# A two-layer graph kernel: source scores by one transpose, a flag read before the last stores, and side work moved between engines

## The chip, the cores and the metric

The kernel runs on all 8 cores of one Trainium2 chip. Each core takes two of the 16 graphs (a "batch" below is one graph: batch 1 is `b = 0`, batch 2 is `b = 1`), and the cores do not talk to each other. The metric is the device time of the slowest core, in microseconds. Engines: TensorE (PE, with its weight loads PEld), VectorE (DVE), ScalarE (ACT), GpSimd (POOL) and SyncE (SP), which issues the transfers.

## What is computed

For each graph of N = 1024 nodes with D = 256 features, H = 4 heads of F = 64:

```python
# layer 0: gated similarity, masked by edge type, sigmoid, aggregate, residual, norm
e   = leaky((x * a0) @ x.T)                 # one type of edge occurs: adj is 0 or 1
x1  = layernorm(x + sigmoid(where(adj == 1, e, -big)) @ x + bias)
# layer 1: graph attention
Wh  = x1 @ W                                # [N, H, F]
e   = leaky(e_src[:, None] + e_dst[None])   # e_src = Wh.a_src, e_dst = Wh.a_dst
out = layernorm(x1 + elu(softmax(where(A > 0, e, -1e9)) @ Wh))
```

The data are float32. Products run in float16 as high and low parts.

## The kernel before, in words

The nodes stand in RT = 8 tiles of 128. Five instruction streams, one for each engine, are written out by hand and meet at semaphores, so an instruction waits for whatever stands ahead of it on its engine. `over_batches` runs `main` for each batch; `main` calls `prepare_next` for pieces of the next batch and `finish_last` for pieces of the one before. `later(b)` is batch 2, `closing(b)` is the last batch, here batch 2 too.

Stages of a batch, in order:

- **Scores.** `score(t)` makes row tile t of the symmetric scores in PSUM. ACT (`squash`) takes two Tanh of it, DVE (`leak`) the larger of the two. In batch 1 DVE then adds 1 (L1244) and ACT copies to float16 (L662). In batch 2 ACT does the addition, in two passes (`high_alpha`, L659 and L660). POOL makes the low part (`split_alpha`, L515), TensorE transposes both (`turn`), DVE multiplies by the mask (`mask_own` L1253, `mask_turned` L1306).
- **Mask.** `edge` is the adjacency in float16. In batch 2 DVE builds tiles 0 to 3 (L1218) and ACT tiles 4 to 7 (`late_edge`, L672), each after the last step of the batch before that read it (`step_used`).
- **Sums.** `add_up(t)` is 24 products (L1018) and one for the bias (L1022), whose operands `bias_rows` and `twos` stand on 33 partitions. DVE adds x and takes the statistics (`take_sum`, L1316, L1319), POOL the inverse root (`scale_rows`, L521, L523), DVE normalises (L1328).
- **Values.** For each tile t: `turn_x1` transposes x1 (L1032), ACT copies the high part (L766), DVE makes the low part (`split_x1`, L1334), and `value(t)` on TensorE makes x1 @ W with the 8 score columns beside it (L1052, 264 columns). Six more products with a stationary operand of 4 columns (L1047) make the source scores once more as rows; ACT (`rows_part`, L771) and DVE (`split_rows`, L1341) put them into `src_rows`. ACT takes `sd` (L779) and `values` (L781) out of PSUM.
- **Peaks.** A short chain over DVE and TensorE (L1408 to L1418, L1098, L1102, L1493 to L1499) makes bounds for the exponentials. `spread(h)` copies a head's source scores to all partitions by two products of 512 columns (L1086).
- **Heads.** 32 steps (h, t): ACT `lift` (L823), DVE `make_step` (L1433), TensorE 32 products (L1133, L1137). DVE reads each head's result out with `take_head` (L1487, L1490).
- **Closing**, batch 2 alone: of heads 0 to 2 POOL does the division (L580) and, after an Exp and a Relu on ACT (L805, L808), an addition (L562); then DVE `add_closing` (L1606). Head 3 is done by DVE. `close` does the last normalisation, SP stores four quarters (L442).

Checks of the input's range run on ACT (`check_adj` L723, one for each of 8 tiles of a batch, and `check_x` L712). If any is exceeded, a flag is set and a second program, `general_path`, does the work again. Its own block begins when all engines have left the first; each engine reads the flag there and jumps over the rest. `L2054` and `L1658` are where the two begin.

## Time and profile before

| | |
|---|---|
| time, 3 runs | 251.82 us median (251.7 to 252.17) |
| profiled execution: its time | 251.89 us |
| profiled execution: its span, slowest core | 250.1 us (the other cores 249.3 to 250.0) |
| PE, PEld | busy 214.1 us (86%), 178.3 us (71%) |
| DVE | busy 200.1 us (80%) |
| ACT | busy 186.1 us (74%) |
| POOL | busy 66.6 us (27%) |
| mean granted TensorE clock | 0.961 to 0.971 of full speed over the cores |

The time is 1.8 us above the span: it has what lies before the first and behind the last instruction. A share of busy time is a mean over stages that have different limits, so the rows below are read stage by stage. In batch 1 the values stage lies at 57.9 to 69.7 us, the heads at 78 to 127.5 us; batch 2 has its values stage at 166 to 177 us, its heads at 182 to 231 us, the closing at 231.6 to 243 us. PE records are modelled at their ends: the distance from one start to the next says more than a length.

### The profile page before, as it was taken

What the parts mean: (1) busy time and instruction counts of PE and PEld (TensorE: products, weight loads), DVE (VectorE), ACT (ScalarE), POOL (GpSimd) and SP (SyncE); (2) the same over time, 40 slices, a digit from 0 to 9 for tenths busy, and PEclk for the clock granted to TensorE, in tenths of its full rate; (3) what the DMA queues carried; (4) which work ended last, traced back from release to release, by engine and by line L of the source; (5) the groups of instructions that cost most, each with busy time, mean ns of one, the idle gap of its engine ahead of it and who ended that gap; (6) DMA issues with size and microseconds to landing.
All of it is one profiled execution on the core that took longest, in us unless ns stands there. A gap on an engine that the chain in (4) does not pass through costs nothing.

```text
span 250.1 us, 7413 instructions; the slowest of 8 cores (249.3 to 250.1 us)
## 1 busy us (share of the span) xinstructions
PE 214.1 (86%) x3052; PEld 178.3 (71%) x3052; DVE 200.1 (80%) x461; ACT 186.1 (74%) x287; POOL 66.6 (27%) x94
## 2 busy tenths in 40 slices
PE   8696999999998989997979879999999999798000
PEld 8354678886636989997867658777679999798000
DVE  2896689866679999999969599986699999986950
ACT  2779999773867998976699976858689999682130
POOL 6323354464000000000053785632000020506030
PEclk9998899999999999999999999999999999999755
DMA  5999204002994000000000000020200000000031
GB/s 119 285 307 312 75 4 143 30 0 85 275 301 184 3 3 3 3 3 3 5 3 0 0 3 0 3 85 0 86 3 4 3 3 3 3 4 3 0 130 45
DMA packets 7521, 15.75 MB, mean 63 GB/s; under 512 B 795, under 2 KB 3132, under 8 KB 7228
## 3 DMA queue, kind: packets, MB, share of 16 engines
q1 hardware_dynamic: 7340, 15.24, 19.8%
q8 instruction: 25, 0.41, 0.7%
q14 instruction: 12, 0.10, 0.1%
q10 hardware_dynamic: 144, 0.00, 0.0%
HBM read 13.15 MB, written 2.10 MB: 61 GB/s over the span
## 4 chain that ended last, share of the span: by engine, by line
PE 38%; DVE 22%; issue 12%; ACT 8%; DVEq 7%; POOL 4%; DMA 2%; ACTq 2%; POOLq 1%; SPq 0%
PE ps L1133 13%; PE ps L1018 8%; PE ps L1137 5%; PE ps L1052 4%; DVE weights L1433 4%; PE ps L978 3%; DMA x_cols<-in_xT_halves 2%; PE ps L1047 2%; DVEq L1318 2%; DVE weights L1428 1%; DVE gated_lo L1259 1%; ACT edge L672 1%; ACT alpha L823 1%; DVE edge_rhs L1460 1%; PE ps L1032 1%
## 5 line engine op out<-in xcount | busy, mean ns | idle before, releaser
L1133 PE MATMUL ps<-step_rhs,weights 128*128 128x130 f16 x1024 | 82.8, 219 | 4.8 <-DVE weights L1433 4.6
L1133 PEld LDWEIGHTS ps<-step_rhs,weights 128*128 128x128 f16 x1024 | 63.5, 97 | 6.9 <-DVE weights L1433 3.4
L1137 PE MATMUL ps<-edge_rhs,edge 128*128 128x65 f16 x768 | 67.2, 193 | 0.0
L823 ACT ACTIVATE alpha<-weights,dst_steep 128x1024 bf16<-128x1024 f32 x58 | 62.6, 1138 | 6.2 <-DVE weights L1433 5.4
L1137 PEld LDWEIGHTS ps<-edge_rhs,edge 128*128 128x128 f16 x768 | 58.9, 97 | 0.0
L1018 PE MATMUL ps<-x_parts,weights 128*128 128x256 f16 x384 | 45.3, 275 | 2.3 <-DVE x_rows L1316 2.3
L1018 PEld LDWEIGHTS ps<-x_parts,weights 128*128 128x128 f16 x384 | 37.3, 99 | 7.2 <-issue 2.6
L515 POOL TENSOR_TENSOR values<-alpha,values 128x896 f16<-128x896 f32 (+7 forms) x15 | 19.2, 1279 | 86.1 <-ACT alpha L660 72.0
L1433 DVE TENSOR_TENSOR weights<-alpha,edge 128x1024 f16<-128x1024 bf16 x58 | 39.4, 700 | 0.6 <-ACT alpha L823 0.6
L580 POOL TENSOR_TENSOR prod_full<-prod_full,inv_sum 128x512 f32<-128x512 f32 x4 | 5.3, 1335 | 49.9 <-DVE inv_sum L1557 49.9
L723 ACT ACTIVATE step_rhs<-adj_cols,minus_one 128x1024 f16<-128x1024 int32 x16 | 18.2, 1141 | 0.4
L1253 DVE TENSOR_TENSOR weights<-values,edge 128x2048 f16<-128x2048 f16 (+7 forms) x16 | 12.9, 808 | 3.2 <-POOL values L515 2.0
L1241 DVE TENSOR_TENSOR alpha<-alpha,ps 128x896 f32<-128x896 f32 (+7 forms) x15 | 10.8, 717 | 4.0 <-ACT ps L646 4.0
L978 PE MATMUL ps<-cols_hi,gated_hi 128*128 128x512 f16 (+3 forms) x44 | 10.8, 327 | 3.3 <-DVE alpha L1244 2.0
L1052 PE MATMUL ps<-W_hi,x_parts 128*128 128x264 f16 x64 | 12.6, 279 | 0.0
L645 ACT ACTIVATE alpha<-ps 128x896 f32<-128x896 f32 (+7 forms) x15 | 9.2, 613 | 4.1 <-DVE weights L1433 3.1
L978 PE MATMUL ps<-cols_hi,gated_lo 128*128 128x512 f16 (+3 forms) x44 | 11.2, 337 | 0.8 <-DVE gated_lo L1259 0.8
L978 PE MATMUL ps<-cols_lo,gated_hi 128*128 128x512 f16 (+3 forms) x44 | 11.0, 333 | 0.6 <-DVE cols_lo L1272 0.6
L1306 DVE TENSOR_TENSOR weights<-ps,edge 128x1792 f16<-128x1792 f16 (+6 forms) x14 | 9.5, 682 | 1.4 <-PE ps L997 1.3
L997 PE MATMUL ps<-ident_half,values 128*128 128x128 f16 x112 | 8.6, 220 | 2.3 <-POOL values L515 2.2
L946 PE MATMUL ps<-ones 128*128 128x128 f32 x56 | 9.5, 339 | 1.1 <-DVE ones L1152 1.1
L523 POOL TENSOR_TENSOR rstd<-var,minus_half 128x1 f32<-128x1 f32 x16 | 9.7, 608 | 2.6 <-issue 0.5
(194 smaller groups left out, 404.6 us busy)
## 6 DMA issues: line engine op xcount, KB each, us to landing
adj_cols<-in_adjT SPq DMA_DIRECT2D x9, 512.0 KB, 11.9
adj_cols<-in_adjT_halves SPq DMA_DIRECT2D x6, 512.0 KB, 13.2
x_cols<-in_xT_halves SPq DMA_DIRECT2D x4, 512.0 KB, 6.1
x_rows<-in_x_tiles SPq DMA_DIRECT2D x2, 1024.0 KB, 12.5
out<-prod_leak SPq DMA_DIRECT2D x2, 512.0 KB, 3.0
out<-x_rows SPq DMA_DIRECT2D x4, 256.0 KB, 2.5
adj_cols<-in_adjT_halves SPq DMA_DIRECT2D x2, 256.0 KB, 11.4
W_ext<-in_W SPq DMA_DIRECT2D x1, 256.0 KB, 14.4
```

The lines of the kernel that those rows point to most:

```text
L515: nc.gpsimd.tensor_tensor(alpha_parts[:, t % 2, 1, 0:width], alpha[:, t % 2, 0:width], alpha_parts[:, t % 2, 0, 0:width], ALU.subtract).th ...
L523: nc.gpsimd.tensor_tensor(rstd[:, t:t + 1], var[:, t:t + 1], minus_half[:, t:t + 1], ALU.pow).then_inc(rstd_ready, 1)
L723: nc.scalar.activation(unused[:, 0:N], adj_cols[:, t, :], ACT.Relu, bias=minus_one[:], accum_out=seen[:, t:t + 1]).then_inc(adj_checked, 1)
L823: nc.scalar.activation(above[:, k % RING, :], src_all[:, h, :], ACT.Relu, bias=dst_steep[:, t, h:h + 1], scale=STEEP).then_inc(above_ready, 1)
L978: last = nc.tensor.matmul(dst, lhs[:, c, own], rhs[:, c, cut], start=(n == 0), stop=(n == len(terms) - 1))
L1018: nc.tensor.matmul(total, weight_parts[:, w, j, t * P:(t + 1) * P], x_parts[:, r, j, :], start=(n == 0), stop=False)
L1052: last = nc.tensor.matmul(ps[:, 4 + t % 2, 0:DX], cols[:, t, c, :], w[:, c, :], start=(n == 0), stop=(n == len(terms) - 1))
L1133: last = nc.tensor.matmul(bank[:, at:at + 2 * F1], step[:, n % STEPS, own], step_rhs[:, part, j, h, :], start=(h >= 1 and i % 3 == 0 and j ...
L1137: last = nc.tensor.matmul(bank[:, at + F1:at + 2 * F1], edge[:, j, own], edge_rhs[:, part, j, h, :], start=False, stop=(j == RT - 1 and pa ...
L1241: last = nc.vector.tensor_tensor(own, own, score_banks(t)[:, 0:width], ALU.max)
L1253: last = nc.vector.tensor_tensor(weight_parts[:, :, t, t * P:N], alpha_parts[:, t % 2, :, 0:width], edge[:, t:t + 1, t * P:N].to_broadcast ...
L1433: nc.vector.tensor_tensor(step[:, n % STEPS, :], above[:, k % RING, :], edge[:, n % RT, :], ALU.min).then_inc(step_ready, 1)
```

## The change

1. `src_rows` is made by one transpose. The six L1047 products per tile, `rows_part` and the four `split_rows` go. In their place: after the values, TensorE transposes the 32 source columns of `sd` (a [128, 32] block), ACT copies the result as the high part, DVE makes the low part. `spread(h)` becomes 8 products of 128 columns with one column of `pick`, broadcast, as the stationary operand.
2. `bias_rows` and `twos` stand on 128 partitions.
3. The wait for the last stores moves behind the flag's read, into the second block.
4. Batch 2's masks: POOL builds tiles 4 and 5, ACT tiles 6 and 7.
5. In batch 2 DVE adds the 1 for t = 0, 1, so ACT has one pass there.
6. ACT's checks move: in batch 2 tiles 0 and 1 at t = 6, 7, tiles 2 to 5 behind the loop, 6 and 7 in the values stage; in batch 1 tile 6 ahead of the third x1 tile, tile 7 in the heads (step 28).
7. POOL's second `cols_lo` of the next batch comes ahead of `scale_rows(7)`; one of DVE's `gated_lo` comes behind `split_x1(7)`.
8. Closing: POOL divides and adds heads 0 and 1 alone, each addition right behind its division; DVE does head 2 behind the last step, and `add_closing(1)` is moved there.

```diff
-        bias_rows = sb("bias_rows", [33, D], F16)
-        twos = sb("twos", [33, P], F16)
+        bias_rows = sb("bias_rows", [P, D], F16)
+        twos = sb("twos", [P, P], F16)
...
# SP
             store_closing()
-            sp.wait_ge(stored, (B - 1) * 32 + len(CLOSING_STORES) * 16)
...
+            sp.wait_ge(fast_stored, stores_counted(B))       # second block, behind the flag's read
...
# POOL
                 elif part == 3:
+                    if later(b):
+                        for t in POOL_EDGES:
+                            early_edge(b, t)
                     split_alpha(b, 0)
+            def early_edge(b, t):
+                pool.wait_ge(adj_in[t], b * 16)
+                pool.wait_ge(step_used, b * (H * RT) - RT + t + 1)
+                nc.gpsimd.tensor_scalar(edge[:, t, :], adj_cols[:, t, :], 1.0, None, ALU.is_equal).then_inc(pool_edges, 1)
...
+                    if t == 7:
+                        prepare_next(1)
                     scale_rows(b, t)
...
                 if closing(b):
-                    for h in range(H - 1):
+                    for h in range(H - 2):
                         divide(b, h)
-                        if h >= 1:
-                            add_relu(h - 1)
-                    add_relu(H - 2)
+                        add_relu(h)
# ACT
-                if later(b):
+                if not adds_one(b, t):                       # adds_one: b == 0 or t < 2
                     nc.scalar.activation(high, own, ACT.Identity, bias=ones[:, 0:1])
                     nc.scalar.activation(own, own, ACT.Identity, bias=ones[:, 0:1]).then_inc(alpha_high, 1)
...
                     elif closing(b):
-                        check_adj(t - 4)
+                        if t >= 6:
+                            check_adj(t - 6)
...
-                for t in range(RT - 4, RT - 2):
+                for t in range(2 if closing(b) else RT - 4, RT - 2):
                     check_adj(t)
...
+                    if t == 2:
+                        check_adj(RT - 2)
                     if t < RT:
                         x1_part(t)
-                    if t == RT + 1:
-                        rows_part(PAIRS - 1)
                     if t >= 2:
                         take_values(t - 2)
-                    if t in (4, 6):
-                        check_adj(RT - 4 + t // 2)
-                    if t % 2 and 3 <= t < RT + 1:
-                        rows_part((t - 3) // 2)
+                    if closing(b) and t == 4:
+                        check_adj(RT - 1)
+                high_rows()
...
+                    if not closing(b) and n == 28:
+                        check_adj(RT - 1, x1_hi.rearrange('p t c q -> p (t c q)'))
# PE
-                    for n, (cols, w, c) in enumerate(terms):
-                        last = nc.tensor.matmul(row_ps(t // 2)[:, t % 2 * P:(t % 2 + 1) * P], w[:, c, D:D + H], cols[:, t, c, :],
-                                                start=(n == 0), stop=(n == len(terms) - 1))
...
-                    for half in range(2):
-                        last = nc.tensor.matmul(ps[:, SRC_BANK + half, :], head_pick[:, h, :], src_rows[:, half * HN:(half + 1) * HN],
+                    for t in range(RT):
+                        last = nc.tensor.matmul(banks(SRC_BANK, 2)[:, t * P:(t + 1) * P],
+                                                pick[:, t * H + h:t * H + h + 1].to_broadcast([2 * NODE_ROWS, P]), src_rows[:],
                                                 start=True, stop=True)
...
                 fill(0, 4)
+                pe.wait_ge(sd_ready, (b + 1) * RT)
+                nc.tensor.transpose(sd_turned, sd[:, 0].rearrange("p t h -> p (t h)"), ident[:]).then_inc(src_turned, 1)
                 pe.wait_ge(peaks_ready, b + 1)
# DVE
-                if b == 0:
+                if adds_one(b, t):
                     dve.drain()
                     last = nc.vector.tensor_scalar(own, own, 1.0, None, ALU.add)
...
+                split_x1(6)
                 prepare_next(0)
-                split_rows(1)
-                split_x1(6)
                 finish_last(("normalise", RT // 2 + 2))
                 split_x1(7)
+                prepare_next(6)                              # gated_low(1, first half)
...
+                def split_rows():
+                    dve.wait_ge(rows_high, b + 1)
+                    nc.vector.tensor_tensor(src_rows[NODE_ROWS:2 * NODE_ROWS], sd_turned, src_rows[0:NODE_ROWS], ALU.subtract
+                                            ).then_inc(rows_split, 1)
...
-                    if h >= 1 and t == 5:
+                    if h >= 1 and t == 5 and not (closing(b) and h == H - 1):
                         invert(b, h - 1)
-                    if closing(b) and h >= 2 and t == 6:
-                        add_closing(h - 2)
+                    if closing(b) and h == 2 and t == 6:
+                        add_closing(0)
+                if closing(b):
+                    invert(b, H - 2)
+                    finish_closing(H - 2)
+                    add_closing(1)
```

`finish_closing(h)` is an elementwise max-and-add, a wait for ACT's Exp, and a min-and-add, each on [128, 8, 64]. `close` calls it for head 3 in place of three instructions of the same shape.

## Rows read from the trace of the kernel before

**Rows 1.** Stages: us, then each engine's busy time (x instructions), PEclk, DMA share
```profile
57.90:69.70 11.80, 11.23 (x109) 8.01 (x109) 8.47 (x16) 8.34 (x28) 2.91 (x3) 1.00 0.72 218
143.00:163.00 20.00, 18.15 (x167) 14.71 (x166) 18.92 (x57) 15.05 (x29) 14.13 (x24) 1.00 0.01 2
166.00:177.00 11.00, 11.00 (x109) 7.99 (x109) 7.12 (x20) 8.18 (x28) 2.47 (x6) 1.00 0.14 48
```
**Rows 2.** Timeline of PE, batch 2, one tile of the values (start, us)
```profile
167.75 0.27 PE L1047 MATMUL ps<-x_parts,W_hi 128*4 128x128 f16 x2
168.18 0.40 PE L1052 MATMUL ps<-W_hi,x_parts 128*128 128x264 f16 x2
168.87 0.38 PE L1032 MATMUL ps<-ident,x_rows 128*128 128x128 f32 x2
...
169.17 0.09 PEld L1047 LDWEIGHTS ps<-x_parts,W_hi 128*4 128x4 f16 x2 [0.17 <-issue]
```
**Rows 3.** Timeline, batch 1, the last normalisation of x1
```profile
60.24 2.13 POOL L474 TENSOR_TENSOR cols_lo<-x_cols,cols_hi 128x1024 f16<-128x1024 f32 x1
60.31 2.21 DVE L1328 TENSOR_SCALAR x_rows<-x_rows,moments,rstd 128x256 f32<-128x256 f32 x1 [0.44 <-POOL rstd L523]
```
**Rows 4.** Timeline of PE, batch 2, the bias product between two sums
```profile
156.67 2.78 PE L1018 MATMUL ps<-x_parts,weights 128*128 128x256 f16 x24
159.39 0.28 PE L1022 MATMUL ps<-bias_rows,twos 33*128 33x256 f16 x1
159.60 2.79 PE L1018 MATMUL ps<-x_parts,weights 128*128 128x256 f16 x24
```
**Rows 5.** Timeline of ACT, batch 2, from the checks into the values
```profile
156.00 1.13 ACT L723 ACTIVATE step_rhs<-adj_cols,minus_one 128x1024 f16<-128x1024 int32 x1
...
157.31 1.15 ACT L723 ACTIVATE step_rhs<-adj_cols,minus_one 128x1024 f16<-128x1024 int32 x1
...
163.01 0.66 ACT L766 ACTIVATE x_parts<-ps 128x256 f16<-128x256 f32 x2 [1.05 <-PE ps L1032]
...
166.43 0.38 ACT L766 ACTIVATE x_parts<-ps 128x256 f16<-128x256 f32 x1 [0.80 <-PE ps L1032]
```
**Rows 6.** Timeline, batch 2, the end of the values and the source rows
```profile
177.01 1.05 PE L946 MATMUL ps<-ones 128*128 128x128 f32 x8
...
178.09 0.41 DVE L1341 SCALAR_TENSOR_TENSOR src_rows<-ps,src_rows 4x256 f16<-4x256 f32 x1
```
**Rows 7.** Timeline, opening of batch 2: DVE, ACT and POOL
```profile
123.47 1.22 DVE L1241 TENSOR_TENSOR alpha<-alpha,ps 128x1024 f32<-128x1024 f32 x1
...
127.70 0.76 DVE L1487 TENSOR_TENSOR boosted<-ps,exp_src 128x390 f32<-128x390 f32 x2 [1.76 <-PE ps L1137]
...
129.62 2.94 ACT L672 ACTIVATE edge<-adj_cols 128x1024 f16<-128x1024 int32 x3
132.47 0.79 ACT L645 ACTIVATE alpha<-ps 128x768 f32<-128x768 f32 x1
...
126.99 2.12 POOL L515 TENSOR_TENSOR values<-alpha,values 128x1024 f16<-128x1024 f32 x1 [64.63 <-ACT alpha L660]
```
**Rows 8.** Groups by form: POOL's nearest prices, us and mean ns
```profile
L572 POOL TENSOR_TENSOR rstd<-var,minus_half 128x4 f32<-128x4 f32 x2 | 2.1, 1047 | 0.3
L461 POOL TENSOR_SCALAR_AFFINE_SELECT head_pick<-head_pick 32x512 f16<-32x512 f16 x2 | 1.2, 625 | 0.4 <-issue 0.4
```
**Rows 9.** Timeline of DVE, batch 2, the last step of the heads
```profile
227.55 0.69 DVE L1606 SCALAR_TENSOR_TENSOR x_rows<-x_cols,x_rows 128x512 f32<-128x512 f32 x1 [2.26 <-POOL x_rows L562]
228.16 1.58 DVE L1433 TENSOR_TENSOR weights<-alpha,edge 128x1024 f16<-128x1024 bf16 x1
229.84 1.65 DVE L1545 BATCH_NORM_STATS2 closing_stats<-x_rows 128x6 f32<-128x128 f32 x8
```
**Rows 10.** Waits of SP's queue: us, times, longest
```profile
SPq L1658 <- PEq L1658: 3.6, 1, 3.6
...
SPq L78 <- DMA out<-x_rows: 2.2, 1, 2.2
```

More of the change, by code:

```diff
@@ L29, with stores_counted, fast_path @@
 NEG_INF = -1e9
-def fast_path(nc, x_tiles, xT_halves, adjT, adjT_halves, gates, bias, W, WT_tiles, a_tiles, a_src, out, flag_sb):
+CLOSING_STORES = 4
+def stores_counted(batches):
+    return (batches - 1) * 32 + CLOSING_STORES * 16
+def fast_path(nc, x_tiles, xT_halves, adjT, adjT_halves, gates, bias, W, WT_tiles, a_tiles, a_src, out, flag_sb, stored):
     B, _, RT, D = x_tiles.shape
@@ L60, in fast_path @@
     LATE_EDGES = tuple(range(RT // 2, RT))
+    POOL_EDGES = LATE_EDGES[:2]
+    ADDED_BY_VECTOR = 2
     SCALE = 64.0
@@ L215, in score_banks @@
             return banks(6 if t == 0 else 2 * ((t + 1) % 2), 2)
[L217 to L227 removed]
+        NODE_ROWS = RT * H
+        sd_turned = ps[0:NODE_ROWS, 2, 0:P]
+        CLOSING_STEP = RT // CLOSING_STORES
         SRC_BANK = 4
@@ L358, in later, with adds_one, late_edges_of, late_edges_until @@
             return b >= 1
+        def adds_one(b, t):
+            return b == 0 or t < ADDED_BY_VECTOR
+        def late_edges_of(b):
+            return LATE_EDGES[len(POOL_EDGES):] if later(b) else LATE_EDGES
+        def late_edges_until(b):
+            return sum(len(late_edges_of(done)) for done in range(b))
         def nothing(*_):
@@ L434, in store_closing @@
             def store_closing():
-                for t0 in CLOSING_STORES:
+                for t0 in range(0, RT, CLOSING_STEP):
                     cut = slice(t0, t0 + CLOSING_STEP)
@@ L458, in _ @@
             for part in range(2):
+                own = slice(NODE_ROWS * part, NODE_ROWS * (part + 1))
                 pool.drain()
-                block_of = head_pick[32 * part:32 * part + 32]
-                nc.gpsimd.affine_select(out=block_of, in_=block_of, compare_op=ALU.not_equal, fill=1.0,
-                                        base=0, pattern=[[-1, H], [0, P]], channel_multiplier=1)
+                nc.gpsimd.tensor_copy(pick[own], ident_half[own, own])
             pool.drain()
-            nc.gpsimd.memset(a_wide[:], 0.0)
-            nc.gpsimd.memset(src_rows[:], 0.0).then_inc(pool_consts, 1)
+            nc.gpsimd.memset(a_wide[:], 0.0).then_inc(pool_consts, 1)
             pool.wait_ge(consts_made, 1)
@@ L733, in main @@
                     if later(b) and t == 2:
-                        for late in LATE_EDGES[1:]:
+                        for late in late_edges_of(b)[1:]:
                             late_edge(b, late)
@@ L778, in take_values @@
                     product = ps[:, 4 + t % 2, :]
-                    nc.scalar.activation(sd[:, t], product[:, D:DX].rearrange("p (s h) -> p s h", s=2), ACT.Copy, scale=1 / SCALE
+                    nc.scalar.activation(sd[:, :, t, :], product[:, D:DX].rearrange("p (s h) -> p s h", s=2), ACT.Copy, scale=1 / SCALE
                                          ).then_inc(sd_ready, 1)
@@ L1274, in prepare @@
                     dve.wait_ge(gated_high, b * 2 + part + 1)
-                    for c in range(KT) if b == 0 or part == 0 else (0,):
+                    for c in range(KT) if b == 0 else (0,):
                         last = gated_low(c, cut)
-                    if b == 0 or part == 0:
+                    if b == 0:
                         last.then_inc(gated_split, 1)
+                elif part == 6:
+                    gated_low(1, slice(0, HN)).then_inc(gated_split, 1)
                 elif part == 4:
@@ L1393, in main @@
                 split_x1(3)
-                split_rows(0)
                 split_x1(4)
@@ L1520, in main @@
                         prepare_next(5)
-                    if n == RT + 1:
+                    if n == (RT + 1 if closing(b) else H * RT - 1):
                         for at in (slice(0, CHECK_AT[3]), slice(CHECK_AT[8], CHECKS)):
@@ L1557, in invert @@
                 last = nc.vector.reciprocal(inv_sum[:, :, h], inv_sum[:, :, h])
-                if closing(b) and h < H - 1:
+                if closing(b) and h < H - 2:
                     last.then_inc(closing_inverted, 1)
@@ L1646, in _, with general_path @@
             nc.vector.tensor_copy(flag_sb[:], ps[0:1, 0, 0:1])
-def general_path(nc, x, xT, adj, gates, bias, W, a_src, a_dst, out, flag_sb):
+def general_path(nc, x, xT, adj, gates, bias, W, a_src, a_dst, out, flag_sb, fast_stored):
     B, N, D = x.shape
```

96 lines of the change are left out of this document (40 added, 56 removed).

## The prediction

> **What bounds the kernel now.** The page comes first: no engine is busy all the time (TensorE 86%), so there is no single bound, and the stretches have to be read one by one. Busy time by stage [rows 1] shows three things. In batch 2's values stage (166 to 177 us) TensorE works 11.00 of 11.00 us, so this stage is as long as its products. In batch 1's the same products take 11.8 us, with 0.57 us in which TensorE is idle. In the sums of batch 2 (143 to 163 us) it is DVE that is full, 18.92 of 20 us; what makes TensorE faster there buys little. Then the timeline of TensorE says what the 11 us are made of [rows 2, 4], that of ACT where it has room [rows 5], and the timeline of the opening and of the last step what DVE and POOL do to each other [rows 3, 7, 9]. Last, SP's waits give the end of the program [rows 10].
>
> **Part 1, the six small products per tile.** From one L1047 to the L1052 behind it: 168.18 - 167.75 = 0.43 us. Behind the transposes of the next tile there is another loss: 168.87 to 169.17 is 0.30 us for two transposes, and the weight load of the small product sits idle 0.17 us [rows 2]. The six 264-column products take 168.87 - 168.18 = 0.69 us for the six, so 0.115 us each, and two 128-column transposes should start 0.11 us apart, as one can read from the 0.38 us that two take with one's 0.27 us (0.22 for two). A tile's period falls from 1.42 to 0.69 + 0.22 = 0.91 us; where a tile has no transpose beside it (the last two) from 1.21 to 0.69. The stage has 6 + 2 tiles: 6 x 0.51 + 2 x 0.52 = 4.1 us per batch, if nothing else comes last.
>
> In batch 1 the stage also loses time to DVE's normalisation of tile 7: 2.21 us in place of some 0.4, because POOL's `cols_lo` runs at 60.24 to 62.37 [rows 3]. Moved ahead of `scale_rows(7)`, that POOL instruction falls into the time in which TensorE is at `add_up(7)` and DVE's next work is not due. TensorE's idle 0.57 us goes. Working down the chain (TensorE turns tile t, ACT copies 0.38, DVE subtracts 0.4, then the product), only tile 3 waits, 0.4 us, since DVE has `take_sum(7)` in front. So batch 1 gains 4.1 + 0.6 - 0.4 = 4.3; one check less in the stage leaves ACT free (8.34 of 11.8 us before [rows 1]). I take 4.4. Bounds: 2.5 (ACT or DVE at a period of 1.1 us) to 4.9.
>
> Batch 2 is different, and here the moved checks cost. A check takes 157.31 - 156.00 = 1.31 us [rows 5]. Before, ACT had checks 3, 4, 5 behind 156.0 us; now it has 1 to 5 there, and check 6 ahead of the third x1 copy: three more. It had 1.05 us of idle time at 163.0 and 0.80 at 166.4 [rows 5]. The third x1 copy goes from 166.43 to 166.43 + 3 x 1.31 - 1.85 = 168.5 us. From there ACT sets the pace: three tiles at 0.91 (2.7, partly beside TensorE's), check 7 (1.3), copy and subtraction of tile 5 (0.85), values 5 to 7 (2.3): 175.4 to 175.6 against 177.0. Gain 1.5; bounds 0 and 3.6 (the checks hidden).
>
> The new chain at the end of the values: TensorE can turn `sd` only behind the four fill products that start at 177.01 [rows 6], so at 177.95; the turn (0.3, an estimate from the two that take 0.38 [rows 2]), ACT's copy (0.27) and DVE's subtraction end at some 178.8. The `split_rows` that it replaces ended at 178.50 [rows 6]. DVE is late by 0.3 us, and with it the peaks; in batch 1, where `score_next` stands in front, by the same. Cost 2 x 0.3 = 0.6; bounds 0 and 1.2. `spread` as 8 x 128 columns instead of 2 x 512 has the same columns; I take 0.
>
> **Part 2, the bias on 128 partitions.** The 24 products of a sum run at 0.107 us each (2.78 us for 24 with the last one's 0.28: (2.78 - 0.28) / 23 = 0.109). The bias product starts 2.72 us after the first, where 24 x 0.109 = 2.61, and what follows starts 0.21 later and not 0.11 [rows 4]. The step in and out of the 33-row shape thus costs 0.1 + 0.1 = 0.21 us, sixteen times. With all 128 rows it is a product like the others. It counts where TensorE is last: six sums of batch 1 (t = 2 to 7, in whose stretch TensorE has no wait for DVE longer than this), 1.2 us; almost none in batch 2, where DVE is full [rows 1]. I take 1.2; bounds 0 (the shape is not the reason) and 2.4.
>
> **Part 3, the flag.** Behind the last store's issue SP waits 2.2 us for it to land, and only then the second block begins, in which SP waits 3.6 us for TensorE to get there [rows 10]. With the wait behind the flag's read, 2.2 lies beside the 3.6: gain 2.2; bounds 0 (what follows waits for the transfer engines) and 2.2.
>
> **Parts 4 and 5, opening of batch 2.** ACT loses two `edge` tiles (2.94 / 3 each, 1.96) and two additions (2.1): 4 us less before 132.47 [rows 7]. But the scores of tile 2 that it needs there come from TensorE, which waits for DVE's `take_head(3)` (127.70) and for POOL's low part; they are ready 0.35 us before 132.47, so at most that is gained. On the other side DVE has two more additions (bounded above by its own instructions of the same widths beside them, 1.22 and 1.09 us; with one input I take 0.7 and 0.6), in the 1.76 us for which it sat idle before 127.70 [rows 7]. POOL has two mask tiles ahead of its low part. No row has this instruction on POOL. Nearest rows: a select with a compare, 512 elements, 0.625 us, so 1.25 for 1024; a power on 4 elements 1.05, so up to 0.26 per element [rows 8]. I take 1.25, the form nearest to it. The first tile can start when step 28 is done. A step is 16 products of 130 and 16 of 65 columns, 1.4 us by the rate of rows 4; step 31 ends just before DVE reads it at 127.70 [rows 7], so step 28 some 4.2 us earlier, at 123.4 us; the second at 124.8; the low part at 126.6 or 127.3 instead of 126.99 [rows 7]. Sum for the opening: between +0.35 gained and the rival below; I take a loss of 0.3.
>
> **Part 8, closing.** Behind step 30, which ends at 227.55 - 2.26 = 225.29, DVE sits 2.26 us for POOL's additions; then its last step takes 1.58 us instead of some 0.7 (POOL's next addition is in its way), and the eight statistics (1.65) stand in front of `take_head(3)`, which starts at 231.6 [rows 9]. Afterwards head 2's `invert`, 0.7, is gone from between steps 29 and 30, so step 31 ends where step 30 did, at 225.3; then head 2's division (1.3 with its reciprocal), `finish_closing` (1.4, two of 0.69) and `add_closing(1)` (0.6) to 228.8; statistics to 230.45; `take_head(3)` at 230.6, a little behind TensorE's end, which at 1.4 us a step without the wait comes more than 1 us sooner too. Gain 1.0. In `close` three instructions become two in a row, 0.35 less. Together 1.4; bounds 0.5 and 2.5.
>
> **Sum.** 4.4 + 1.5 - 0.6 + 1.2 + 2.2 - 0.3 + 1.4 = 9.8 us. Against the profiled execution's own 251.89 that is 242.1; it lies 0.07 above the runs' median, so 242.0 us. The other moved checks cost nothing: batch 1's tile 7 stands at step 28 of the heads, where ACT afterwards is idle until batch 2's scores (a run with no cover would pay 1.3); DVE's moved `gated_lo` is covered by the wait for the last `sd`.
>
> **Rivals.**
>
> *DVE and POOL in each other's way.* DVE's additions at 124.7 and 126.5 us meet POOL's second mask tile and its low part (2.12 us). Rows 3 show what a meeting costs: the one that comes second stands until the other has ended, 1.8 us for a DVE instruction of 0.4. If POOL is first both times, DVE is at `take_head(3)` 2.8 us late and TensorE's scores with it; less the 0.35 of room, 2.5 us: 244.5 us. For: the times are within 0.1 us of each other, by my own working. Against: DVE's addition follows directly on its own instruction. Chance 0.2. The Trainium skill, SBUF — State Buffer, on who interferes with whom, says that whichever of the two issues first holds the shared pair for its whole instruction and the other fully blocks; rows 3 agree, with 2.21 us against POOL's 2.13.
>
> *The values stage of batch 1 is not TensorE's.* With a period of 1.1 us set by ACT or DVE and nothing left of the bias, batch 1 gains 3 and not 5.6: 244.6 us. For: DVE has 8.47 us of work in it, and `take_sum(7)` comes late. Against: its share falls with the four `split_rows`. Chance 0.13.
>
> *The flag's move does nothing.* If the jump over the second program waits for transfers that now meet the stores, the 2.2 us come back: 244.2 us. Chance 0.1.
>
> *POOL's compare is slow (slower than before).* Place: the two mask tiles ahead of `split_alpha(0)`. Price d each: the low part starts at 123.4 + 2d instead of 126.99, and everything behind it. It eats the other 10.1 us when 2d - 3.6 > 10.1, from d = 6.9 us on. At ten times the select's rate, 12.5 us each, the loss is 21.4: 263 us. For: the power's 0.26 us per element [rows 8] shows that POOL has operations of that kind. Against: a select, which also compares, is fast. Chance 0.04. The Trainium skill, GPSIMD Engine Reference, on elementwise work and its side-by-side cycle accounting, gives about 12 cycles per element for branching that depends on the data, which by its 1.2 GHz would be 10.2 us a tile as an estimate, and 258 us in all; no row here shows such a branch.
>
> **How the numbers follow.** Forecast 0.51, with its own range 240.4 to 243.6; the rivals as above; 0.02 that the parts cancel to within 0.2% of the time (0.5 us, about what a measurement of this kernel tells from no change). The range takes in the first three rivals with their spread: 240.0 to 246.0. Faster 0.94, same 0.02, slower 0.04.
>
> **What would show it.** Part 1: no L1047, and PE starts of L1052 0.91 us apart per tile in batch 1. Part 2: the product behind L1022 follows after 0.11 us. Batch 2: ACT without idle time from 156 us to the sixth x1 copy. Part 3: SP's wait for the stores overlaps the wait in the second block. Opening: POOL's compare near 1.25 us, DVE's `take_head(3)` directly behind TensorE. Closing: no wait of DVE for L562, `take_head(3)` about 1 us earlier. I am wrong if the values stage of batch 1 stays over 9 us, if the mask tiles take more than 2 us, or if the tail behind the last store is as long as before.

## The result and the profile after

| | before | after |
|---|---|---|
| time | 252.0 us median (251.7 to 252.44, 4 runs) | 249.31 us median (248.82 to 249.41, 4 runs) |
| ratio to before | | 0.9888, interval 0.9867 to 0.9909 |
| profiled execution's span, slowest core | 250.1 us | 247.0 us |

The change gains 2.7 us. The forecast was 9.8 us, the range 240.0 to 246.0: the direction was right, the size was not, and the time lies outside the range. To see where the rest went, both profiles are cut at the same events (start of the first or last such row of the timeline). The first three columns are of the slowest core, the fourth is the change of the median over the eight cores, and the last is what the forecast's terms make of the stretch:

| stretch, us | before | after | change | change, median core | forecast |
|---|---|---|---|---|---|
| start to the last head product of batch 1 | 127.25 | 121.14 | -6.1 | -5.6 | -5.3 |
| to the first sum product of batch 2 (the opening) | 6.97 | 12.01 | +5.0 | +3.9 | +0.3 |
| to the last bias product (the sums) | 31.53 | 32.40 | +0.9 | +1.1 | 0 |
| to the last product of the values | 11.04 | 10.40 | -0.6 | -0.6 | -1.5 |
| to the first head product | 10.77 | 11.09 | +0.3 | +0.3 | +0.3 |
| to the last `take_head` | 44.06 | 43.46 | -0.6 | -0.6 | -1.0 |
| to the flag's cast | 10.24 | 9.92 | -0.3 | -0.3 | -0.4 |
| to the end of the span | 8.24 | 6.58 | -1.7 | -1.6 | -2.2 |
| sum | 250.10 | 247.00 | -3.1 | -3.4 | -9.8 |

Batch 1 gave what was forecast, then the opening of batch 2 gave back 3.9 us on most cores and 5.0 on the slowest. First the part that went right. Timeline of TensorE in batch 1's values; it answers to [rows 2], which are of batch 2:

```profile
56.70 0.39 PE L1063 MATMUL ps<-W_hi,x_parts 128*128 128x264 f16 x2
...
57.59 0.39 PE L1063 MATMUL ps<-W_hi,x_parts 128*128 128x264 f16 x2
...
58.77 0.39 PE L1063 MATMUL ps<-W_hi,x_parts 128*128 128x264 f16 x2
...
63.66 0.39 PE L1063 MATMUL ps<-W_hi,x_parts 128*128 128x264 f16 x2
```

There is no product with four columns any more, and the first of them to the last takes 6.96 us, where the stage, counted from its first four-column product, took 11.23. The period is 0.89 us where nothing waits and 1.18 for two tiles (57.59 to 58.77 is the first). Now the opening of batch 2, POOL, then DVE and TensorE; it answers to [rows 7]:

```profile
117.47 5.65 POOL L520 TENSOR_SCALAR edge<-adj_cols 128x1024 f16<-128x1024 int32 x2 [58.69 <-PE ps L1151]
123.09 3.96 POOL L533 TENSOR_TENSOR values<-alpha,values 128x1024 f16<-128x1024 f32 x2
125.31 2.82 DVE L1267 TENSOR_TENSOR weights<-values,edge 128x2048 f16<-128x2048 f16 x1 [1.69 <-POOL values L533]
121.25 0.23 PE L1151 MATMUL ps<-edge_rhs,edge 128*128 128x65 f16 x2
125.27 1.67 PE L1015 MATMUL ps<-ident_half,values 128*128 128x128 f16 x14 [3.79 <-POOL values L533]
126.73 1.06 PE L996 MATMUL ps<-cols_hi,gated_hi 128*128 128x512 f16 x2
130.82 0.81 ACT L661 ACTIVATE alpha<-ps 128x768 f32<-128x768 f32 x1 [7.02 <-PE ps L996]
```

The two mask tiles take 2.8 us each, not 1.25. The low part starts 1.95 us behind TensorE's last step of batch 1 (121.14), where before it started ahead of it (126.99 against 127.25). TensorE waits 3.79 us for it, and what stands behind runs slowly: two 512-column products take 1.06 us, before the change 0.59. Stages of the opening, in the columns of [rows 1], where the last busy time, with its count, is POOL's and the number behind it the granted clock:

```profile
113.00:121.00 8.00, 8.00 (x148) 6.90 (x146) 7.77 (x14) 5.42 (x7) 3.53 (x2) 1.00 0.04 13
121.30:125.30 4.00, 0.21 (x6) 0.09 (x3) 2.09 (x5) 2.12 (x3) 4.00 (x3) 0.87 0.00 0
125.30:130.60 5.30, 5.30 (x27) 3.27 (x28) 4.21 (x4) 0.00 (x0) 2.81 (x2) 0.50 0.00 0
```

From 125.3 to 130.6 us the granted clock is 0.50, the 1.2 GHz level, behind 4 us in which TensorE was busy for 0.21. ACT has nothing to do there at all (0.00): it waits 7.02 us for these scores.

That is core 6, the slowest. The other seven have the same two mask tiles (2.9 and 2.8 us each) and the same late low part, but they spend half as long at the lower level, and their opening takes 10.6 to 10.9 us. Core 0, then core 6, over the same stretch:

```profile
122.00:133.00 11.00, 8.53 (x67) 5.78 (x68) 7.23 (x11) 4.96 (x6) 5.32 (x4) 0.84 0.01 1
122.00:133.00 11.00, 7.73 (x48) 4.83 (x49) 6.37 (x9) 3.98 (x5) 6.11 (x4) 0.69 0.00 0
```

The mean clock there is 0.84 on the seven and 0.69 on core 6. So 5.0 us is the worst case, and 3.9 us (10.84 less 6.96, the medians) is what a run that cures the opening can be expected to gain.

The second loss is in the sums. DVE and POOL of the changed kernel at 142 to 150 us:

```profile
143.54 1.18 POOL L533 TENSOR_TENSOR values<-alpha,values 128x512 f16<-128x512 f32 x1 [0.51 <-ACT alpha L676]
143.64 1.37 DVE L1604 SCALAR_TENSOR_TENSOR prod_leak<-x_parts,prod_leak 128x256 f32<-128x256 f32 x1
147.39 1.17 POOL L607 TENSOR_TENSOR prod_leak<-prod_full,x_rows 128x512 f32<-128x512 f32 x1
147.46 1.65 DVE L1267 TENSOR_TENSOR weights<-values,edge 128x1024 f16<-128x1024 f16 x1
148.78 1.10 POOL L533 TENSOR_TENSOR values<-alpha,values 128x384 f16<-128x384 f32 x1 [0.22 <-ACT alpha L676]
149.03 1.13 DVE L1604 SCALAR_TENSOR_TENSOR prod_leak<-x_parts,prod_leak 128x256 f32<-128x256 f32 x1
```

Each DVE instruction begins 0.07 to 0.25 us behind one of POOL's and ends a little behind it: 1.37, 1.65 and 1.13 us, where the same shapes take 0.42, 0.69 and 0.42 when POOL is still, 2.6 us in all. Before there was one such meeting in this stretch, of 0.44 us, so 2.2 are new. The stage in the columns of [rows 1]:

```profile
143.00:150.00 7.00, 4.52 (x30) 3.52 (x31) 6.83 (x11) 2.34 (x5) 5.53 (x7) 0.76 0.00 0
```

TensorE waits for DVE here. The three long instructions are there on all eight cores, with the same lengths within 0.02 us. The mean clock of 0.76 is not the cause: on six of the cores it is 1.00 in this stretch, and their sums take 32.6 us, no less than the 32.4 of this one.

### The profile page after: what moved, and what is told of

Read it like the earlier page. It is cut to its first block, busy times and chain, and to the rows that moved or that the text cites. A ratio compares the mean times of both kernels' runs of the same rounds, so it can differ in the third digit from the quotient of the medians.

```text
span 247.0 us, 7309 instructions; the slowest of 8 cores (245.3 to 247.0 us)
## 1 busy us (share of the span) xinstructions
PE 207.2 (84%) x3006; PEld 179.2 (73%) x3006; DVE 202.0 (82%) x459; ACT 180.3 (73%) x276; POOL 67.8 (27%) x92
## 4 chain that ended last, share of the span: by engine, by line
PE 30%; DVE 21%; ACT 17%; issue 12%; DVEq 8%; POOL 4%; ACTq 3%; DMA 2%; POOLq 1%; SPq 0%
PE ps L1147 8%; PE ps L1036 7%; ACT alpha L839 6%; PE ps L996 4%; PE ps L1063 3%; ACT step_rhs L739 3%; DVE weights L1448 3%; PE ps L1151 3%; DMA x_cols<-in_xT_halves 2%; DVEq L1336 2%; POOL edge L520 2%; DVE gated_lo L1273 2%; DVEq L1547 2%; DVE weights L1267 1%; PE ps L1015 1%
## 5 line engine op out<-in xcount | busy, mean ns | idle before, releaser
L1036 PE MATMUL ps<-x_parts,weights 128*128 128x256 f16 x384 | 46.0, 278 | 3.5 <-DVE x_rows L1334 3.5
L520 POOL TENSOR_SCALAR edge<-adj_cols 128x1024 f16<-128x1024 int32 x2 | 5.7, 2836 | 58.7 <-PE ps L1151 58.7
L1267 DVE TENSOR_TENSOR weights<-values,edge 128x2048 f16<-128x2048 f16 (+7 forms) x16 | 15.5, 967 | 4.7 <-POOL values L533 3.7
L739 ACT ACTIVATE step_rhs<-adj_cols,minus_one 128x1024 f16<-128x1024 int32 x15 | 17.1, 1142 | 0.6
L661 ACT ACTIVATE alpha<-ps 128x896 f32<-128x896 f32 (+7 forms) x15 | 9.2, 614 | 10.6 <-PE ps L996 8.9
L996 PE MATMUL ps<-cols_hi,gated_hi 128*128 128x512 f16 (+3 forms) x44 | 11.9, 358 | 3.5 <-DVE alpha L1258 2.0
L596 POOL TENSOR_TENSOR prod_full<-prod_full,inv_sum 128x512 f32<-128x512 f32 x3 | 3.9, 1304 | 36.3 <-DVE inv_sum L1576 36.3
L1015 PE MATMUL ps<-ident_half,values 128*128 128x128 f16 x112 | 9.3, 231 | 4.4 <-POOL values L533 4.3
L996 PE MATMUL ps<-cols_hi,gated_lo 128*128 128x512 f16 (+3 forms) x44 | 11.9, 356 | 1.0 <-DVE gated_lo L1273 1.0
L1015 PEld LDWEIGHTS ps<-ident_half,values 128*128 128x128 f16 x112 | 7.5, 104 | 6.3 <-POOL values L533 5.7
L996 PE MATMUL ps<-cols_lo,gated_hi 128*128 128x512 f16 (+3 forms) x44 | 11.9, 355 | 0.0
```

What stands on the lines that cost most here:

```text
L739: nc.scalar.activation(unused[:, 0:N], adj_cols[:, t, :], ACT.Relu, bias=minus_one[:], accum_out=seen[:, t:t + 1]).then_inc(adj_checked, 1)
L996: last = nc.tensor.matmul(dst, lhs[:, c, own], rhs[:, c, cut], start=(n == 0), stop=(n == len(terms) - 1))
L1015: last = nc.tensor.transpose(turned_parts(t)[:, part, j * P:(j + 1) * P], alpha_parts[:, t % 2, part, (j + 1) * P:(j + 2) * P], ident_half[:])
L1036: nc.tensor.matmul(total, weight_parts[:, w, j, t * P:(t + 1) * P], x_parts[:, r, j, :], start=(n == 0), stop=False)
L1267: last = nc.vector.tensor_tensor(weight_parts[:, :, t, t * P:N], alpha_parts[:, t % 2, :, 0:width], edge[:, t:t + 1, t * P:N].to_broadcast ...
```

## Experiments

Each was timed beside the kernel before on its own chip (medians of before 252.0 to 252.35).

| kernel | us, median | ratio to before, interval |
|---|---|---|
| after | 249.31 | 0.9888 (0.9867 to 0.9909) |
| after, ScalarE builds the masks | 245.64 | 0.9747 (0.9693 to 0.9801) |
| after, low part between the mask tiles | 246.55 | 0.9785 (0.9726 to 0.9843) |
| after, TensorE busy with 26 products | 249.07 | 0.9877 (0.9822 to 0.9932) |
| after, checks in the loop | 246.03 | 0.9773 (0.9707 to 0.9840) |
| after, masks by ScalarE and checks in the loop | 242.43 | 0.9602 (0.9581 to 0.9623) |
| after, TensorE busy with 13 products | 247.53 | 0.9817 (0.9789 to 0.9844) |
| after, store wait in its old place | 250.98 | 0.9958 (0.9941 to 0.9975) |
| before, with parts 4 and 5 alone | 255.96 | 1.0152 (1.0127 to 1.0176) |
| after, bias on 33 rows | 250.12 | 0.9908 (0.9881 to 0.9935) |
| after, a copy in place of the comparison | 245.65 | 0.9724 (0.9689 to 0.9759) |
| both edits, and ScalarE adds the 1 | 242.21 | 0.9597 (0.9562 to 0.9631) |
| before, with part 8 alone | 251.39 | 0.9964 (0.9947 to 0.9982) |

### Who builds the masks

```diff
-    POOL_EDGES = LATE_EDGES[:2]
+    POOL_EDGES = ()
```

> The kernel after, but ScalarE builds all four late mask tiles of batch 2 (as before the change); VectorE still adds the 1 for t = 0, 1. Theory A (the opening of batch 2 lost its time to GpSimd's two mask tiles, 2.84 us each in front of the low part, and to the half clock behind TensorE's 4 us of idle time): the low part starts at about 119.6 instead of 123.1 us, TensorE keeps its full clock, the tanh of tile 2 starts near 125.7 instead of 130.8, and the kernel takes 244.2 us, 5 less than after. Rival B (the sums of batch 2 are as long as VectorE's work, so what the opening gives back is lost there again): 247.5 to 249.3 us, with the first sum earlier but the values stage where it was.

Measured 245.64 us, 3.7 less. In its profile the opening takes 7.13 us (12.01 after), 4.9 less, as theory A said; the low part starts at 121.48, TensorE waits 1.75 us and keeps its clock of 1.00, and ACT's tanh starts at 127.00. The sums behind it swallowed little: they take 32.8 us, 32.4 after. So A holds and B falls. That the median shows 3.7 and not 4.9 fits the other cores: their opening falls from 10.84 to 7.13 us, by 3.7, and only on the slowest core of after was it 12.01. In this kernel it is 7.13 or 7.14 on all eight.

### The price: comparison or width

```diff
-                nc.gpsimd.tensor_scalar(edge[:, t, :], adj_cols[:, t, :], 1.0, None, ALU.is_equal).then_inc(pool_edges, 1)
+                nc.gpsimd.tensor_copy(edge[:, t, :], adj_cols[:, t, :]).then_inc(pool_edges, 1)
```

> The kernel after, in which GpSimd builds its two mask tiles by a copy with conversion from int32 in place of the comparison with 1 (for masks of 0 and 1 the result is the same). If the comparison is what is dear: the copy takes about 1.3 us, the two tiles 3 us less, TensorE stays at full clock, 245 us. If width and types set the price: 2.8 us again and 249.3 us.

Measured 245.65 us. POOL in its profile, same tile, types and width:

```profile
119.45 1.06 POOL L520 CAST edge<-adj_cols 128x1024 f16<-128x1024 int32 x1 [58.64 <-PE ps L1151]
120.84 1.56 POOL L520 CAST edge<-adj_cols 128x1024 f16<-128x1024 int32 x1 [0.34 <-PE ps L1151]
122.68 4.35 POOL L533 TENSOR_TENSOR values<-alpha,values 128x1024 f16<-128x1024 f32 x2 [0.27 <-ACT values L678]
```

1.06 and 1.56 us, against 2.84 us, the mean of the two comparisons: it is this instruction that is dear, and neither the 1024 elements nor the conversion from int32. Whether the comparison makes it so, or any `tensor_scalar` on GpSimd would cost as much, no run shows. With the copy POOL is done before the low part's operand is there, the opening takes 7.13 us, and the whole loss of the opening is gone with the masks still on POOL.

### The order on POOL

```diff
                     if later(b):
-                        for t in POOL_EDGES:
-                            early_edge(b, t)
+                        early_edge(b, POOL_EDGES[0])
                     split_alpha(b, 0)
+                    if later(b):
+                        early_edge(b, POOL_EDGES[1])
```

> The kernel after, with GpSimd's order mask tile 4, low part of tile 0, mask tile 5 instead of both mask tiles first. Theory A: the low part starts at 120.4 us, 2.7 earlier, TensorE waits only 1.3 us and stays at full clock, the tanh of tile 2 starts near 125.2: 5.5 us less than after, 243.8 us. Rival B (VectorE's sums swallow it): 247.5 to 249.3 us. A variant of A in which mask tile 5 is late for VectorE's second masking (it ends at 125.4, masking could start at 124.0): 245 us.

Measured 246.55 us: better than after, 2.8 us worse than theory A said. The opening did become short, 7.36 us. What I had left out is the work behind the second tile: the low part of tile 1 starts at 126.41 and the division at 128.25, and ACT's Exp waits for that division.

```profile
128.25 1.06 POOL L597 TENSOR_TENSOR prod_full<-prod_full,inv_sum 128x512 f32<-128x512 f32 x1
129.34 1.91 ACT L891 ACTIVATE x_parts<-prod_full 128x2048 f32<-128x2048 f32 x1 [1.13 <-POOL prod_full L597]
134.11 0.82 DVE L1256 TENSOR_TENSOR alpha<-alpha,ps 128x640 f32<-128x640 f32 x1 [2.40 <-ACT ps L663]
```

```profile
143.00:150.00 7.00, 7.00 (x44) 5.19 (x43) 6.47 (x15) 2.11 (x5) 4.03 (x7) 0.61 0.01 2
```

The second fence is the stage. ACT stands 1.13 us, DVE then waits 2.40 for ACT, and the clock at 143 to 150 us is 0.61. The sums take 34.8 us on this core, the slowest, and 33.6 on the other seven, where they took 32.6 in after.

### The clock's share

```diff
                     if s == 1 and later(b):
+                        keep_busy(2, 26)        # 13 in the second kernel
                         turn(0)
```

> The kernel after, with 26 products that nobody reads on TensorE between its last step of batch 1 and its wait for the low part of tile 0 in batch 2 (extra work, the result is the same). This separates the two halves of theory A. If the half clock is part of the loss: the granted clock stays 1.00 from 121 to 133 us, the 42 turns and score products behind the wait take about 4.3 instead of 7.2 us, and the kernel takes 246.5 to 247 us. If only GpSimd's price counts (ScalarE or VectorE would be last anyway): 249.3 us.

Measured 249.07 us, no gain. The clock was 1.00, but the 26 float32 products (each is two records of the trace) took 6.0 us, not the 3.4 that I had reckoned, and ended at 128.4, 1.9 us behind the time at which TensorE started its turns after (126.5 on this profile's scale). The run decided nothing, so it was made again with half of them.

> As the kernel with a busy opening, with 13 unread products in place of 26: there they ran for 6.0 us, to 128.4, longer than the wait for the low part, so that the turns started 1.9 us later than GpSimd allowed, and what the clock gave back was lost again. With 13 they end at 125.4. If the half clock is part of the loss: granted clock 1.00 or near it behind 125.3 us, 2 to 2.6 us less than after, 247 us. If it is not: 249.3.

Measured 247.53 us, 1.8 less than after. Its stages, and then TensorE's timeline:

```profile
121.30:125.30 4.00, 3.84 (x46) 3.64 (x43) 2.77 (x5) 2.80 (x3) 4.00 (x2) 1.00 0.00 0
125.30:130.60 5.30, 4.65 (x43) 3.17 (x44) 4.38 (x5) 1.59 (x3) 3.49 (x3) 1.00 0.01 3
```

```profile
125.95 0.95 PE L1015 MATMUL ps<-ident_half,values 128*128 128x128 f16 x14 [0.81 <-POOL values L533]
126.74 0.59 PE L996 MATMUL ps<-cols_hi,gated_hi 128*128 128x512 f16 x2
```

Useless products, which end before the low part is there, make the kernel faster: the opening takes 9.17 us instead of 12.01. It is 9.17 to 9.19 on all eight cores. So 2.2 us of the loss (9.17 against 6.97) are that POOL's low part is later, and the rest is the half clock: 1.7 us on most cores (10.84 against 9.17), about the 1.8 that the time shows, and 2.8 on the slowest.

### The checks

```diff
                     elif closing(b):
-                        if t >= 6:
-                            check_adj(t - 6)
+                        check_adj(t - 4)
...
-                for t in range(2 if closing(b) else RT - 4, RT - 2):
+                for t in range(RT - 4, RT - 2):
```

> The kernel after, with ScalarE's checks of batch 2 for tiles 0 to 3 back at t = 4 to 7 of the loop (6 and 7 stay in the values stage). Theory C (without the checks at t = 4, 5 ScalarE's high parts and GpSimd's low parts come earlier, into VectorE's chain, which then stands behind GpSimd three times, 2.2 us, between 143 and 151 us; and two checks more stand ahead of the third x1 copy): 2.2 us back in the sums and up to 2 in the values stage, 246 us. Rival (the checks' place does not matter, since ScalarE has room): 249.3 us.

Measured 246.03 us, 3.3 less. The sums take 30.4 us (32.4 after), the values behind them 8.8 (10.4). ACT, POOL and DVE in its profile, and then the stage:

```profile
140.92 1.13 ACT L739 ACTIVATE step_rhs<-adj_cols,minus_one 128x1024 f16<-128x1024 int32 x1
143.68 1.16 POOL L533 TENSOR_TENSOR values<-alpha,values 128x512 f16<-128x512 f32 x1 [1.06 <-ACT alpha L676]
143.23 0.41 DVE L1603 SCALAR_TENSOR_TENSOR prod_leak<-x_parts,prod_leak 128x256 f32<-128x256 f32 x1
146.10 0.69 DVE L1266 TENSOR_TENSOR weights<-values,edge 128x1024 f16<-128x1024 f16 x1
```

```profile
142.50:149.50 7.00, 5.38 (x53) 4.89 (x54) 6.67 (x18) 5.93 (x12) 5.73 (x8) 1.00 0.01 2
```

A check of 1.3 us on ACT holds ACT's high part back, with it POOL's low part, and DVE's two instructions get through at 0.41 and 0.69 us. The clock stays at 1.00.

The masks are still on POOL here, and one core of this profile, core 2, shows the opening without the clock's part. TensorE waits 3.78 us for the low part, as long as in after, but keeps its full clock:

```profile
121.50:125.40 3.90, 0.19 (x5) 0.06 (x2) 2.10 (x5) 2.12 (x3) 3.90 (x3) 1.00 0.00 0
125.40:130.60 5.20, 5.13 (x51) 3.65 (x52) 4.86 (x5) 2.08 (x3) 2.91 (x3) 1.00 0.00 0
```

Its opening takes 9.16 us, beside 10.7 to 10.9 on six cores and 11.60 on the slowest. That is the 9.17 of the kernel with 13 unread products, without any product added. It also shows that the same wait does not cost the same each time.

### Both together

> The kernel after with both edits: ScalarE builds all four late mask tiles of batch 2, and its checks of tiles 0 to 3 stand at t = 4 to 7. If theories A and C name two separate losses, the two gains (3.7 and 3.3 us) add up: 242.3 us. If both edits free the same time, about 245 us. At 242 us nearly all of the forecast of 242.0 is recovered by undoing parts 4 and 6 of the change.

Measured 242.43 us, 6.9 less than after: 3.7 and 3.3 add up. They are two separate losses.

### The masks alone

Parts 4 and 5 put into the kernel before, everything else as it was.

> The kernel before with parts 4 and 5 of the change alone: GpSimd builds mask tiles 4 and 5 of batch 2 in front of the low part, VectorE adds the 1 for t = 0, 1. Theory A: the low part starts 2.2 us later against the end of batch 1's heads than before, TensorE waits 4 us and falls to half clock, and the first sum comes 5 us later than before in the same terms: slower than before by 3 to 5 us, 255 to 257. Rival B (VectorE's sums swallow it): within 1 us of before, 252 to 253.

Measured 255.96 us, 3.6 slower than before, 3.8 by the ratio. POOL there: `L525 ... x2` 5.53 us from 123.29, the low part at 128.78. On the slowest core the granted clock is 0.52 from 131 to 136.5 us, and the opening takes 11.65 us instead of 6.97; on six of the eight it takes 10.6 to 10.7, 3.8 more than before, which is the loss in the time. The loss needs nothing of the rest of the change.

### Who adds the 1

```diff
     POOL_EDGES = ()
-    ADDED_BY_VECTOR = 2
+    ADDED_BY_VECTOR = 0
```

> The kernel with both edits (ScalarE builds the masks, checks in the loop), and ScalarE adds the 1 for t = 0, 1 too, as before the change. ScalarE has two passes more (1.14 and 1.03 us) ahead of the tanh of tile 2, where it waited 0.96 us for the scores: 1.2 us slower than with both edits, 243.6 us. If VectorE's two additions (0.69 and 0.63 us) cost as much as they save: 242.4 us.

Measured 242.21 us, the same as with both edits. ACT does its two passes more and starts the tanh of tile 2 without a wait; but DVE's first masking, which ran beside POOL's second low part at 2.79 us, takes 1.23 again. The opening is 7.13 us, where it was 7.15. Part 5 is worth nothing here, in either direction.

### The flag, the bias, the closing

```diff
             store_closing()
+            sp.wait_ge(stored, stores_counted(B))
```

> The kernel after, with the wait for the last stores back behind their issue, ahead of the end of the first block. If part 3 gives what the tail in the two profiles shows (last flag cast to the end 8.24 us before, 6.58 after): 1.7 us slower than after, 251.0 us. By the forecast's own term 2.2: 251.5. If the tail became shorter for another reason: 249.3.

Measured 250.98 us, 1.7 slower than after: part 3 is worth 1.7. SP's waits after, against [rows 10]:

```profile
SPq L1679 <- PEq L1679: 3.2, 1, 3.2
...
SPq L1679 <- DMA out<-x_rows: 0.6, 1, 0.6
```

The two waits made 2.2 + 3.6 before and make 3.2 + 0.6 now. They overlap, but not wholly: 0.6 us of the landing still sticks out.

```diff
-        bias_rows = sb("bias_rows", [P, D], F16)
-        twos = sb("twos", [P, P], F16)
+        bias_rows = sb("bias_rows", [33, D], F16)
+        twos = sb("twos", [33, P], F16)
```

> The kernel after with the bias product back on 33 partitions. By the forecast's term the step in and out of the 33-row shape costs 0.21 us each time, and counts six times, where TensorE is last in batch 1's sums: 1.2 us slower than after, 250.5 us. If it counted in all sixteen sums: 2.5 to 3.4 us, 252. If the shape is not the reason: 249.3.

Measured 250.12 us, 0.8 slower than after by the medians, 0.5 by the ratios (0.0020 of 252); the intervals overlap, so the time alone is weak evidence, but the rows are plain. TensorE of this kernel, and then of after:

```profile
46.51 0.28 PE L1040 MATMUL ps<-bias_rows,twos 33*128 33x256 f16 x1
46.72 0.28 PE L1015 MATMUL ps<-ident_half,values 128*128 128x128 f16 x2
```

```profile
45.19 0.27 PE L1040 MATMUL ps<-bias_rows,twos 128*128 128x256 f16 x1
45.30 0.28 PE L1015 MATMUL ps<-ident_half,values 128*128 128x128 f16 x2
```

0.21 us to the next product with 33 rows, 0.11 with 128. Over the sums of batch 1, from the first sum product to the last bias product, the cores of after and of this kernel can be compared. Where the stretch is longest, it takes 32.30 us with 128 rows and 33.53 with 33, and the medians are 32.29 and 33.44: 1.2 us, the size of the forecast's term. The closing was put into the kernel before alone: POOL's loop over heads 0 and 1, DVE's division of head 2 and `finish_closing` behind step 31, `close` as after.

> The kernel before with part 8 (the closing) alone. By the forecast's term 1.4 us faster than before, 250.7 us beside 252.1. By the two profiles, which show 0.6 us from the heads' start to the last head's taking and 0.3 from there to the flag's cast: 0.9 faster, 251.2 us. If VectorE's wait for GpSimd was covered: no difference.

Measured 251.39 us against 252.18: 0.8 faster, 0.9 by the ratio. From the first head product to the last `take_head` it takes 43.49 us (44.06 before), from there to the flag's cast 9.91 (10.24).

## Why the prediction was wrong, step by step

**Part 1, batch 1: right in size.** 4.4 us was forecast for the values with the bound 2.5 to 4.9; the stage became 4.3 shorter, with a free period of 0.89 us against 0.91. No run takes part 1 or part 7 alone, so this rests on the rows. POOL's `cols_lo`, moved, did not fall where nothing was due: it held DVE's L1219 for 2.03 us at 53.87, and TensorE waits 0.55 at 56.45. The forecast's own claim that this cost nothing was a little off.

**Part 1, batch 2: the term was too large.** It was forecast at 1.5: 0.6 by the profiles with the checks where the change puts them, and 2.3 with them in the loop (11.04 before, 8.72 with both edits). The mechanism that the forecast gave, ACT's three more checks ahead of the third x1 copy, is what the rows show: that copy starts at 169.03 us, forecast 168.5. ACT in after, the check and the copy behind it:

```profile
167.71 1.14 ACT L739 ACTIVATE step_rhs<-adj_cols,minus_one 128x1024 f16<-128x1024 int32 x1
...
169.03 0.38 ACT L783 ACTIVATE x_parts<-ps 128x256 f16<-128x256 f32 x1
```

**The new source rows at the end: right in batch 2.** 0.3 us was forecast there, and 0.3 is measured (10.77 to 11.09). In batch 1 nothing is seen (11.76 from the last value product to the first head product before, 11.70 after).

**Part 2: mechanism right.** The term was 1.2. The sums of batch 1 show 1.2, but 0.5 to 0.8 of it reaches the time, and the two intervals overlap. In batch 2 sums and values together take 43.1 us with either shape (medians over the cores), so there it gave nothing, as forecast. **Part 3:** the term 2.2 was taken at its upper bound; it measured 1.7. **Part 8:** the term was 1.4, measured 0.8 to 0.9. In the kernel with part 8 alone DVE's step 31 ended 0.4 us later than I wrote (226.29, less the 0.57 by which the heads start later in its profile, is 225.7; forecast 225.3). The rows of after show where that comes from: POOL's addition for head 1 runs at 219.47 for 1.56 us, and DVE's step at 220.54 takes 1.05 instead of 0.69 behind it.

**Parts 4 and 5, the opening: the step that failed.** The forecast was a loss of 0.3 us, and it was 3.9 on most cores and 5.0 on the slowest. The sentence that failed is "I take 1.25, the form nearest to it". The nearest row was a select on 32 partitions, f16 to f16 [rows 8]; the comparison on 128 partitions from int32 takes 2.84 us. The forecast's own sign of being wrong, mask tiles over 2 us, was met. With a copy, which does take 1.06 and 1.56, the opening is 7.13 us against 6.97, a loss of 0.16. So the timing of the chain was right and the price in it was not. The rival had been named (a slow comparison, from 6.9 us each on slower), with 4 chances in 100, but only at ten times the price; by its own rule, 2d - 3.6, a price of 2.84 costs 2.1 us, and the loss at full clock is 2.2.

**What no step of the forecast had** is the rest, 1.7 us on most cores and 2.8 on the slowest: TensorE's idle time of 1.58 us in the opening became 3.79, and behind it the granted clock was 0.50 for 5.3 us. I priced a late operand as a shift by its lateness. The Trainium skill, TensorE: Matmul & The Clock Gate, part 1 (the HAM clock gate), says that the array's clock is 1.2 GHz when it has been idle and 2.4 GHz when it is busy. The rows above agree, at 1.06 us for two 512-column products against 0.59. One core of the kernel with the checks in the loop is an exception, at 1.00 behind a wait of 3.78 us. The kernel with 13 unread products shows what the clock costs.

**Part 6, the checks: the second step that failed.** It was priced only where checks were added, and priced at nothing where they were taken away, since DVE is full in the sums. But what leaves ACT's queue changes when POOL starts, and POOL and DVE hold each other up. The kernel with the checks in the loop gains 3.3 us, 2.0 of them in the sums and 1.6 in the values by its profile. The rival "DVE and POOL in each other's way" was the right mechanism at the wrong place: I looked for it at DVE's two additions in the opening. There the first took 0.69 us, undisturbed, and the second 1.31 in place of 0.63, so that `take_head(3)` started 0.75 us behind the last head product and not 0.30; TensorE was waiting for the low part all the same. DVE's first masking behind it took 2.82 us against 1.23, and where ScalarE added the 1 that length was gone and the time no shorter (242.21 against 242.43, within the runs' spread). What cost time came at 143 to 150 us, on top of a meeting at L1267 (1.70 us for 1280 columns) that the kernel before has as well. The Trainium skill, SBUF — State Buffer, on who interferes with whom, says that a DVE instruction with two inputs in SBUF contends with a GpSimd one that reads SBUF. L1604 and L1267 are such instructions, and the trace agrees: L1604 took 1.37 us in place of 0.42.

**The sum.** With the masks on ACT and the checks in the loop the kernel takes 242.43 us, and 242.0 was forecast for the whole. That is not a forecast that came true: in that kernel batch 2's values give 0.8 more than their term, the opening 0.1 more, and the flag, the bias and the closing about 1.5 less together.

**What stays open.** Batch 1's sums, from the first product to the last bias product, take 30.9 to 32.3 us over the eight cores of after, in one execution and with the same code. They are 32.3 on the cores that start them early (up to 23.6 us) and shortest, 30.9, on the one that starts last (24.7). What sets the start of a core was not looked into, nor why some cores spend longer at the lower clock in the opening. The copy on POOL together with the checks in the loop was not run.

## What to carry to other kernels

Price an instruction that no row shows from a row with the same count of partitions, types and width, and if the operation itself is new, let the range hold double and triple of it. Where a wait of TensorE grows to some microseconds, price the products behind it at the lower clock as well: here that was 1.7 us of a loss of 3.9 on most cores and 2.8 of 5.0 on the slowest. Look at all cores before a stretch is given a price, since the slowest one alone overstated this loss by 1.1 us. And when work is taken out of a queue that has room, ask what starts earlier because of it: an engine that is not the bottleneck may then meet the one that is.

## What the runs showed of the hardware

- On GpSimd a comparison with a constant, 128 x 1024, int32 to f16, takes 2.84 us (2.8 ns for each of the 1024 elements); a copy with the same conversion took 1.06 and 1.56 us. The Trainium skill, GPSIMD Engine Reference, section 3.1 (elementwise, side-by-side cycle accounting), has about 12 cycles for an element with branching that depends on the data. At the 1.2 GHz by which that section of the Trainium skill counts, it would be 10.2 us as an estimate. The 2.84 us measured are far below it, so this comparison is no such case.
- A float32 product of 128 x 128 by 128 columns takes 0.23 us of TensorE's time at full clock (26 in 6.0 us), twice what I had reckoned.
- Behind a wait of TensorE of 3.8 us in the opening of batch 2 the granted clock of after was 0.50 for a while on all eight cores. In the kernel with the checks in the loop it was so on seven, and on the eighth it stayed at 1.00 behind a wait of 3.78 us. Behind waits of 1.6 to 1.8 us there (before, and masks by ScalarE) it stayed at 1.00 on every core.
- Products that nobody reads, put into that wait, gained 1.8 us of 249.3.
